# Both expert layers as seven block products instead of eight, over 1024 slots

## The edit

The 4096 slots are taken in four rounds of 1024. In each round both layers are a 2 x 2 block product in Strassen's form (the variant with shared sums): seven products of half size, where eight were, in the order 1, 2, 6, 7, 5, 3, 4 for the second layer.

- The sums of weight blocks are made once, by VectorE, in 16 chunks in the 32 logits steps (`mix_w`), four operations of 128 x 1024 each; the chunks are loaded through GpSimd's queue and written to HBM, blocks and sums (`store_prep`).
- The weights no longer stay in SBUF: 15 units a round, 8 of 128 x 7168 and 7 of 128 x 8192 bf16, are streamed through a ring of four (`load_unit`).
- The sums of the slots' blocks are four VectorE operations a round (`mix_x13`, `mix_x24`).
- In the first layer a group is 7 products of four matmuls. ScalarE and VectorE copy and add partial results between them (`copy_4`, `copy_2`, `sum_11`, `sum_22`, `sum_21`); products of one group are interleaved with those of the next.
- GpSimd makes the sums of the hidden blocks, 16 operations of 128 x 2048 bf16 a round (`mix_h1` to `mix_h4`); TensorE waits for pieces of them (`mix_ok`).
- The slot maximum's transposes move from the second expert round to the end of the dispatch stage.

```diff
+ORD2 = (1, 2, 6, 7, 5, 3, 4)
...
+        prep = [reg_f[:, i * 8192:i * 8192 + UW] for i in range(2)]
+
+        ring = [reg_f[:, 0:8192], reg_f[:, 8192:16384], reg_a[:, 0:8192], reg_s[:, 0:8192]]
+        h11, h12 = reg_h[:, 0:8192], reg_h[:, 8192:16384]
+        h21, h22 = xn_tm[:, 0:8192], xn_tm[:, 8192:16384]
+        hs1 = reg_a[:, 8192:16384]
+        x_b11, x_b21, x_b12, x_b22, x_t1, x_t2, x_t4 = [
+            xn_fm[:, i * 2048:(i + 1) * 2048] for i in range(7)]
+        s_1 = m_run[:, 0:512]
+        s_2 = [m_run[:, (1 + i) * 512:(2 + i) * 512] for i in range(2)]
+        s_4 = m_run[:, 1536:2048]
+        r_12 = [m_run[:, i * 512:(i + 1) * 512] for i in range(4)]
+        r_4 = [xn_fm[:, 14336 + i * 1024:14336 + (i + 1) * 1024].bitcast(F32) for i in range(2)]
+        p_stage = [reg_e[:, i * 2048:(i + 1) * 2048] for i in range(2)]
+        BA = (6, 7, 3, 1)
+        BB = (4, 2, 0, 5)
+
+        def lhs1(j, gi, pr, kk):
+            u = ring[j % 4]
+            c = {1: gi * 1024, 2: gi * 1024 + 512, 7: 2048 + gi * 1024, 4: 2048 + gi * 1024 + 512,
+                 5: 4096 + gi * 512, 6: 5120 + gi * 512, 3: 6144 + gi * 512}[pr] + kk * 128
+            return u[:, c:c + 128]
+
+        rhs1 = {1: x_b11, 2: x_b21, 3: x_b22, 4: x_t4, 5: x_t1, 6: x_t2, 7: x_b12}
+        lhs2 = {1: h11, 2: h12, 6: h11, 7: h21, 5: hs1, 3: h12, 4: h22}
+
...
+        def prep_step(c):
+            return 2 + (17 * c) // 10
+
...
+                def store_prep(c):
+                    e.wait_ge(pw_ok, 4 * c + 4)
+                    b = prep[c % 2]
+                    if c < 8:
+                        e.dma_start(dr["w1_s"][c], b).then_inc(pw_out[c % 2], 16)
+                    else:
+                        t0 = (c - 8) * 1024
+                        for i, n in enumerate((0, 3, 1, 5)):
+                            src = b[:, (i // 2) * 2048:(i // 2 + 1) * 2048].rearrange(
+                                "p (m h x) -> p m h x", m=2, h=2)[:, :, i % 2, :]
+                            e.dma_start(dr["w2_s"][n, :, t0:t0 + 1024].rearrange(
+                                "p (m x) -> p m x", m=2), src).then_inc(pw_out[c % 2], 16)
+                        e.dma_start(dr["w2_t"][:, :, t0:t0 + 1024].rearrange("n p x -> p n x"),
+                                    b[:, 4096:7168].rearrange("p (n x) -> p n x", n=3)
+                                    ).then_inc(pw_out[c % 2], 16)
+
...
+                def load_unit(u):
+                    k, j = u // 15, u % 15
+                    if u >= 4:
+                        kp, jp = (u - 4) // 15, (u - 4) % 15
+                        if jp < 8:
+                            e.wait_ge(h_mm, hm(4, 16 * kp + 2 * jp + 2))
+                        else:
+                            e.wait_ge(q_mm, qm(ORD2[jp - 8], 4 * kp + 4))
+                    if j < 8:
+                        e.dma_start(ring[u % 4][:, 0:UW], dr["w1_s"][j]).then_inc(u_in[u % 4], 16)
+                    else:
+                        e.dma_start(ring[u % 4], w2_unit(ORD2[j - 8])).then_inc(u_in[u % 4], 16)
+
...
+                def load_x(k):
+                    for i in range(2):
+                        e.dma_start(xn_fm[:, i * 4096:(i + 1) * 4096], dr["sl_sp"][2 * k + i]
+                                    ).then_inc(sl_in, 16)
+
...
+                def mix_h1(k, c):
+                    a, z = c * 2048, (c + 1) * 2048
+                    e.wait_ge(ha_ok, ha("12", 16 * k + 4 * c + 4))
+                    e.wait_ge(ha_ok, ha("22", 16 * k + 4 * c + 4))
+                    e.tensor_tensor(hs1[:, a:z], h21[:, a:z], h22[:, a:z], ALU.add
+                                    ).then_inc(mix_ok, 1)
+
+                def mix_h3(k, c):
+                    a, z = c * 2048, (c + 1) * 2048
+                    e.wait_ge(ha_ok, ha("11", 16 * k + 4 * c + 4))
+                    e.tensor_tensor(h21[:, a:z], h11[:, a:z], h21[:, a:z], ALU.subtract
+                                    ).then_inc(mix_ok, 1)
+
+                def mix_h2(k, c):
+                    a, z = c * 2048, (c + 1) * 2048
+                    if c == 0:
+                        e.wait_ge(q_mm, qm(1, 4 * k + 4))
+                        e.wait_ge(mix_ok, mx(1, 4 * k + 4))
+                    e.tensor_tensor(h11[:, a:z], hs1[:, a:z], h11[:, a:z], ALU.subtract
+                                    ).then_inc(mix_ok, 1)
+
+                def mix_h4(k, c):
+                    a, z = c * 2048, (c + 1) * 2048
+                    if c == 0:
+                        e.wait_ge(q_mm, qm(2, 4 * k + 4))
+                        e.wait_ge(mix_ok, mx(2, 4 * k + 4))
+                    e.tensor_tensor(h12[:, a:z], h12[:, a:z], h11[:, a:z], ALU.subtract
+                                    ).then_inc(mix_ok, 1)
+
...
+                def mix_late(k):
+                    mix_all(k, 3, 4)
+                    for c in range(4):
+                        mix_h2(k, c)
+                    for c in range(4):
+                        mix_h4(k, c)
+
+                for k in range(3):
+                    mix_all(k, 0, 3)
+                    e.wait_ge(h_mm, hm(4, 16 * (k + 1)))
+                    for i in range(2):
+                        e.wait_ge(sl_out[i], 16 * (k + 2))
+                    load_x(k + 1)
+                    mix_late(k)
+                    store_out(k, 2 * k, 0, 0, "p11")
+                    store_out(k, 2 * k + 1, 1, 1, "p22")
+                    store_out(k, 2 * k, 1, 0, "p12")
+                    store_out(k, 2 * k + 1, 0, 1, "p21")
...
-                def hidden(k, hc):
-                    u = HC * k + hc
-                    if k == 0 and hc % 8 == 0:
-                        e.wait_ge(w1_in[hc // 8], 64 if hc < 16 else 16)
-                    if hc == 0 and k >= 2:
-                        e.wait_ge(sl_in[k % 2], 16 * (k // 2))
-                    if hc == 0 and k < 2:
-                        e.wait_ge(d_ev, 56 + 8 * k)
-                    if u < 4:
-                        e.wait_ge(l_cp, 4 * SC - 3 + u)
-                    else:
-                        e.wait_ge(h_act, u - 3)
-                    for j in range(DJ):
-                        mm = e.matmul(bank[u % 4][:, 0:512], w1_at(hc, j),
-                                      sl[k % 2][:, j * 512:(j + 1) * 512],
-                                      start=(j == 0), stop=(j == DJ - 1))
+                def product1(k, g_, pr, bk, first):
+                    u = unit1(k, g_ // 2)
+                    for kk in range(4):
+                        mm = e.matmul(bank[bk][:, 0:512], lhs1(u, g_ % 2, pr, kk),
+                                      rhs1[pr][:, kk * 512:(kk + 1) * 512],
+                                      start=(first and kk == 0), stop=(kk == 3),
+                                      skip_group_check=not first)
                     mm.then_inc(h_mm, 1)
 
-                def expert_out(k, st):
-                    t = 4 * k + st
-                    if t == 4:
+                def hidden_a(k, g_):
+                    n = 16 * k + g_
+                    if g_ % 2 == 0:
+                        u = unit1(k, g_ // 2)
+                        e.wait_ge(u_in[u % 4], 16 * (u // 4 + 1))
+                    if g_ == 0:
+                        e.wait_ge(xt_ok, 4 * (k + 1))
+                    if k == 0 and g_ == 0:
                         e.wait_ge(rb_ev, 4)
-                    if t >= 2:
-                        e.wait_ge(p_ev, 2 * (t - 1))
-                    elif t == 0:
                         e.wait_ge(t_ev, 2 * SC)
-                    else:
                         e.wait_ge(d_ev, 64)
-                    for hc in range(HC):
-                        if st == 0:
-                            e.wait_ge(h_act, HC * k + hc + 1)
-                        if t == 0 and hc % 8 == 0:
-                            e.wait_ge(w2_in[hc // 8], 16)
-                        for half in range(2):
-                            mm = e.matmul(bank[4 + 2 * (t % 2) + half][:, 0:512],
-                                          reg_h[:, hc * 512 + st * 128:hc * 512 + (st + 1) * 128],
-                                          w2_at(hc, half), start=(hc == 0), stop=(hc == HC - 1))
-                    mm.then_inc(p_mm, 1)
+                    if g_ >= 3:
+                        e.wait_ge(ha_ok, ha("12", n - 2))
+                    elif k >= 1:
+                        if g_ == 1:
+                            e.wait_ge(q_ev, qe("p12", 4 * k))
+                        else:
+                            e.wait_ge(q_ev, qe("p21", 4 * k - (1 if g_ == 0 else 2)))
+                    product1(k, g_, 1, g_ % 3, True)
+                    if g_ >= 1:
+                        e.wait_ge(hs_ok, hs("11", n))
+                    elif k >= 1:
+                        e.wait_ge(q_ev, qe("p12", 4 * k - 1))
+                    product1(k, g_, 2, 3, True)
+
+                def hidden_b(k, g_):
+                    n = 16 * k + g_
+                    e.wait_ge(ha_ok, ha("c2", n + 1))
```

(241 more changed lines are left out.)

463 lines of the change are left out of this document (280 added, 183 removed).

## The computation

```python
h = _layernorm(x, axis=-1) * (1 + ca) + sa
x = x + ga * _L0_attn_ref(h, ...)
h = _layernorm(x, axis=-1) * (1 + cb) + sb
x = x + gb * _L0_ffn_ref(h, ...)

# _L0_ffn_ref: w1 is 1024 x 4096, w2 is 4096 x 1024
logits = jnp.einsum('bsd,etd->bset', xn, se)
dispatch = jax.nn.softmax(logits, axis=1)
slots = jnp.einsum('bsd,bset->betd', xn, dispatch)
h = jax.nn.gelu(slots @ w1, approximate=False)
processed = h @ w2
combine = jax.nn.softmax(logits.reshape(b, s, e * t), axis=-1)
out = jnp.einsum('bnd,bsn->bsd', processed.reshape(b, e * t, d), combine)
```

## The kernel as it stood

| What | Value |
|---|---|
| Time, median of 3 runs (lowest, highest) | 1983.26 us (1980.65, 1985.17) |
| Span of the profiled execution, slowest core | 1983.6 us |
| TensorE busy | 1847.4 us (93%) |
| VectorE busy / ScalarE busy | 741.6 us (37%) / 567.3 us (29%) |
| GpSimd busy | 157.1 us (8%) |
| GELU, 128x512 from PSUM, ScalarE | 597 ns each, 256 of them |
| Gating, 128x512 from PSUM, VectorE | 686 ns each |
| DMA traffic, mean | 214.35 MB, 108 GB/s |
| Granted TensorE clock, mean of the core | 0.983 |
| Clock by 40 slices, in tenths | `9998999789999999999999999999999999999999` |

### One profiled run, no edit

The page is one execution under the profiler, slowest core; times in us unless marked ns, Lnnn a source line. Parts: engine busy times, 40 slices in busy tenths (PEclk is TensorE's granted clock), DMA queues, the critical chain, the costliest instruction groups (busy, mean ns, idle before and its releaser), DMA issues.

```text
span 1983.6 us, 24738 instructions; the slowest of 8 cores (1969.1 to 1983.6 us)
## 1 busy us (share of the span) xinstructions
PE 1847.4 (93%) x9490; PEld 863.6 (44%) x9490; DVE 741.6 (37%) x898; ACT 567.3 (29%) x875; POOL 157.1 (8%) x178
## 2 busy tenths in 40 slices
PE   2797886789999999999999999999999999999997
PEld 1353443334444444444444444444444444444443
DVE  1565687466565555400100000000000010269993
ACT  1242577544444343221120303021120203213330
POOL 2014454000000000000000000000000000000000
PEclk9998999789999999999999999999999999999999
DMA  9964226686666674630001000000001003377741
GB/s 168 222 136 75 99 107 180 143 206 184 169 179 181 172 197 132 191 128 11 32 1 43 1 16 27 11 32 12 32 6 38 1 21 128 107 235 255 234 146 64
DMA packets 69346, 214.35 MB, mean 108 GB/s; under 512 B 5616, under 2 KB 34672, under 8 KB 59888
## 3 DMA queue, kind: packets, MB, share of 16 engines
q1 hardware_dynamic: 53600, 145.64, 20.9%
q0 software_dynamic: 15632, 67.13, 17.9%
HBM read 194.94 MB, written 76.55 MB: 137 GB/s over the span
## 4 chain that ended last, share of the span: by engine, by line
PE 76%; DMA 2%; DVE 1%; issue 1%; ACT 0%; DVEq 0%; SPq 0%; POOL 0%; ACTq 0%; POOLq 0%
PE bank L1227 22%; PE bank L1248 22%; PE bank L1208 11%; PE bank L1183 10%; PE bank L1284 9%; PE bank L1195 1%; DMA xn_tm<-L_sp 1%; DMA rm_rep<-slot_embeds 1%; DVE z_sl L1413 1%; ACT reg_h L1525 0%; PE bank L1265 0%; SPq L1123 0%; PE bank L1294 0%; DVE reg_a L1377 0%; DVE xn_tm L1406 0%
## 5 line engine op out<-in xcount | busy, mean ns | idle before, releaser
L1566 ACT ACTIVATE reg_h<-bank 128x512 bf16<-128x512 f32 x256 | 152.8, 597 | 719.4 <-PE bank L1227 719.4
L1398 DVE TENSOR_TENSOR reg_e<-bank,gb_rep 128x512 bf16<-128x512 f32 x56 | 36.1, 686 | 690.3 <-PE bank L1248 690.3
L1183 PE MATMUL bank<-xn_fm,reg_h 128*128 128x512 bf16 x1024 | 232.3, 386 | 10.7 <-ACT reg_h L1525 8.5
L1248 PE MATMUL bank<-reg_a,reg_h 128*128 128x512 bf16 x1024 | 226.2, 379 | 0.0
L1248 PE MATMUL bank<-xn_tm,reg_h 128*128 128x512 bf16 x1024 | 226.2, 379 | 0.0
L1208 PE MATMUL bank<-reg_a,xn_tm 128*128 128x512 bf16 x1024 | 225.7, 379 | 0.5 <-DVE reg_s L1387 0.5
L1227 PE MATMUL bank<-reg_s,reg_f 128*128 128x512 bf16 x1024 | 222.6, 379 | 0.2 <-DVE reg_s L1387 0.2
L1227 PE MATMUL bank<-reg_s,xn_fm 128*128 128x512 bf16 x1024 | 222.5, 379 | 0.0
L1183 PEld LDWEIGHTS bank<-xn_fm,reg_h 128*128 128x128 bf16 x1024 | 101.5, 99 | 135.5 <-issue 19.2
L1227 PEld LDWEIGHTS bank<-reg_s,xn_fm 128*128 128x128 bf16 x1024 | 100.0, 98 | 121.3 <-issue 0.6
L1248 PEld LDWEIGHTS bank<-reg_a,reg_h 128*128 128x128 bf16 x1024 | 100.3, 98 | 120.7
(11 more groups left out here) (179 smaller groups left out, 1641.3 us busy)
## 6 DMA issues: line engine op xcount, KB each, us to landing
L_sp<-reg_h SPq DMA_DIRECT2D x32, 1024.0 KB, 8.8
xn_tm<-L_sp SPq DMA_DIRECT2D x20, 1024.0 KB, 12.6
xr<-x SPq DMA_DIRECT2D x32, 512.0 KB, 4.6
rm_rep<-slot_embeds SPq DMA_DIRECT2D x28, 512.0 KB, 9.8
w_bf<-w POOLq DMA_DIRECT2D x24, 512.0 KB, 8.5
x_sp<-xr SPq DMA_DIRECT2D x16, 512.0 KB, 2.6
reg_h<-se_t POOLq DMA_DIRECT2D x8, 1024.0 KB, 12.3
reg_a<-x_sp POOLq DMA_DIRECT2D x16, 512.0 KB, 7.2
```

The source lines that it names most:

```text
L1183: mm = e.matmul(bank[nb][:, 0:512], se_g[(i // 4) % 2][:, c:c + 128], xn_fm[:, j * N + nb * 512:j * N + (nb + 1) * 512], start=(j == 0), s ...
L1248: mm = e.matmul(bank[4 + 2 * (t % 2) + half][:, 0:512], reg_h[:, hc * 512 + st * 128:hc * 512 + (st + 1) * 128], w2_at(hc, half), start=(h ...
L1566: e.activation(reg_h[:, hc * 512:(hc + 1) * 512], bank[u % 4][:, 0:512], AF.Gelu).then_inc(h_act, 1)
```

## Expected

TensorE was taken to set the time where the change acts: 1983.3 - 112.2 + 10 (first steps) + 12 (waits in the rounds) is about 1893 us, taken as 1889 as part of the waits may hide; range 1870 to 1925.

## On the chip

Change in run time: -4.9%.

The change makes the kernel faster. The ratio of its time to the time before is 0.9506, with a 95% interval of 0.9488 to 0.9524: 1884.74 and 1885.73 us against 1980.65 to 1986.92 us. The forecast was 1889 us, 94 us less; the profiled executions lie 100.4 us apart (1983.6 and 1883.2 us).

What follows compares the result with a forecast made beforehand.

Steps and rivals of the forecast that it cites:

- The main cause: Expert layers: seven block products for eight leave 3,584 of 4,096 matmuls, so 897.5 / 8 = 112.2 us come off.
- The chain between the products of a group: First layer: per group TensorE 6.1 us, ScalarE six operations near 0.6, VectorE four near 0.69; about 1 us slack.
- GpSimd's four sums ahead of product 6 of the second layer: Second layer: four pieces of about 4.2 us, 17 us against a window of 16.6; charged 1 us per round.
- The charge of 10 us in the first logits steps: First logits steps: VectorE nearly full, weight sums about 4.6 us a chunk, first loads perhaps late; 10 us charged.
- The charge of 2 us a round for starting the layers and turning between rounds: Expert rounds: starting the layers and turning between rounds adds 2 us each round, within some 12 us in all.
- The weight stream: Expert layers: 117 MB in about 785 us, 150 GB/s, where the combine stage moved 243 GB/s.
- The forecast's way to about 2070 us: Weight stream: eight cores get only 120 GB/s each, 117 MB take 980 us instead of 785; slower given 0.07.
- The expectation of 180 us for the doubled stream: Each weight unit loaded twice: 240 us a round in place of 194.5, about 180 us more, 2065 us.
- The combine stage: Stage after the expert layers: forecast to stay as it is.
- 4 us that the forecast took off because waits may hide: Final sum: about 1893 us taken as 1889, as part of the waits may hide.

## Afterwards

### Why the forecast of 1889 us was right, and which of its terms were not

**The main cause.** The kernel is faster because TensorE makes 3,584 matmuls in the expert layers instead of 4,096. At 0.2159 us each that is 110.5 us, and the layers became 105.6 us shorter (884.1 to 778.4 us). With 256 matmuls put back into the first layer alone, the layers took 55.2 us longer, and with 256 put back into the second alone 50.3 us, which is 55.3 less the 4.9 us of gaps that went away. Together that is 105.5 of the 105.6 us. The forecast took 112.2 us, an eighth of the layers' busy time in the profile before; each merged stretch in it counts the depth of the pipeline at its end, and the pace between starts (6.91 us for 32) is the better figure.

**The chain between the products of a group had room.** In the first layer ScalarE and VectorE copy and add partial results between a group's seven products. The forecast counted 6.1 us of TensorE against four operations near 0.69 us on VectorE and six near 0.6 us on ScalarE, with about 1 us to spare in the waits. No wait of TensorE on either engine was seen inside a group, and the 256 matmuls put there cost their full time.

**GpSimd's four sums ahead of product 6 of the second layer: the size held, in part by luck.** The forecast was 17 us of work in a window of 16.6 us, charged at 1 us a round though the two differ by 0.4. In the first three rounds the four operations took 17.0 us and TensorE waited 0.95, 0.96 and 0.96 us; it waited 1.39 us in the fourth. But an operation of GpSimd takes 4.06 us and not the 4.2 forecast. The first two did, and the third and fourth took 4.51 and 4.50 us, in turns with VectorE's gating, which the forecast did not have:

```profile
977.36 4.06 POOL L1304 TENSOR_TENSOR reg_h<-reg_a,reg_h 128x2048 bf16<-128x2048 bf16 x1
985.85 4.50 POOL L1304 TENSOR_TENSOR reg_h<-reg_a,reg_h 128x2048 bf16<-128x2048 bf16 x1
```

That is 0.9 us a round, nearly the whole wait; four at 4.06 would have just met the window. This is an estimate from these rows, as no run moved the gating alone. In the fourth round the four took 16.1 us, but began 1.3 us later in the round. With the sums moved to VectorE, which takes 1.22 us for what takes GpSimd 4.06 us, the layers took 4.9 us less.

**The charge of 10 us in the first logits steps: the step that failed.** VectorE makes the sums of weight blocks there. The forecast took an operation of 1,024 bf16 elements on VectorE at half the row maximum's time, about 1.15 us, and let the excess fall on the path. The operations took 0.69 us, a chunk 2.8 us, in steps where VectorE waited for ScalarE anyway, and TensorE's two large waits there stayed at 8.8 us (8.5 before). The row that was used to price it was a reduction in f32, another operation and another type. The page "VectorE: DVE Perf Modes" of the Trainium skill, in its perf-mode table, gives two-input operations in bf16 twice the f32 rate, 1224 ns for 2,048 elements; this case's trace agrees, with 1219 to 1225 ns. What the weight preparation did cost was not in the forecast: it filled the DMA engines (share 1.01 at 500 to 600 us, 0.69 before), the slot embeddings' loads held ScalarE for 50.3 us instead of 1.3, and 2.5 us of it reached TensorE on the profiled core, nothing on five of the eight. That the weight chunks delayed those loads is read from the traces, and not shown by a run.

**The charge of 2 us a round for starting the layers and turning between rounds, 8 us: a step that failed too.** TensorE waited 1.0 us once, at the start, for the last slots, and at no turn: the gaps of successive rounds lie 194.5 us apart, and 896 matmuls at 0.2158 us and the 1.1 us that one gap costs make 194.5.

**The weight stream.** It was forecast to need 150 GB/s and not to matter. It ran at 171 to 178 GB/s with the other traffic, TensorE never waited for it, and only with twice the loads did the kernel become 64 us slower. The forecast's way to about 2070 us, eight cores getting 120 GB/s each, did not come: with twice the loads each of the eight moved 299 to 301 GB/s over 750 us. (By its own terms, 195 us more than 1889, it would have been 2084; nothing in the rows gave the 120.) The expectation of 180 us for the doubled stream was wrong, as it added up landing times of single loads, which overlap when more than one is under way.

**The combine stage.** It was forecast to stay as it was, and between the two profiled cores it did (228.7 and 228.6 us). On four other cores it was 4.3 us longer, as VectorE's first sum over the combine weights now starts behind its last gating and TensorE waits 2.3 to 2.4 us for it and then goes on for some matmuls at the lower clock level (24 took 6.9 us instead of 5.2 on core 1). The slowest core before had such a wait already.

So the mechanism held, and part of the closeness is terms that cancel. The charges of 10 and 8 us were 14.9 us too high together: 3.1 us was found for both, the 1.0 us at the start and 1.1 us from comparing two different cores included. Against that stand 4 us that the forecast took off because waits may hide, with no row behind it, 1.7 us too much gain, 0.9 us too little for GpSimd's gaps, and 2.1 us behind the layers that it did not have. That leaves 94.2 us less forecast, where 100.4 us came between the profiles.

### What to carry to other kernels

When one engine works without a gap, work taken off it is worth its pace between starts, and the forecast then is a list of places where the new side work can make it wait: price each with a row of the same operation and type, and set it against the window that the order of work leaves. A kernel that spends seven eighths of the matmuls pays in other currencies; here VectorE got 365 us more, GpSimd 285 us and DMA 136 MB, and nearly all of it fitted into idle time. Look also at what the new work shares: transfers that filled the DMA engines made another load late, GpSimd and VectorE slowed each other in SBUF, and VectorE's last gating moved the first sum of the next stage. None of the three was in the forecast. And compare core by core: the slowest core before and after need not be the same one, and between the two the longer combine stage didn't show.

### What was not expected of the hardware

While GpSimd worked through two-input operations in SBUF, VectorE's operations with both inputs in SBUF took 3.93 us instead of 0.69 (128x512 f32) and 5.08 instead of 1.22 us (128x2048 bf16). That is 3.2 and 3.9 us on top, a little less than one GpSimd operation (4.06 to 5.03 us in that stretch); those with an input in PSUM kept their 0.68 us, and with GpSimd's sums moved away all were short again. In the first three rounds the two took turns, one operation each, as the timeline of VectorE in the changed kernel shows:

```profile
977.57 4.40 DVE L1750 TENSOR_TENSOR reg_e<-m_run,gb_rep 128x512 bf16<-128x512 f32 x1
981.89 0.67 DVE L1744 TENSOR_TENSOR m_run<-m_run,bank 128x512 f32<-128x512 f32 x1
982.67 3.77 DVE L1750 TENSOR_TENSOR reg_e<-m_run,gb_rep 128x512 bf16<-128x512 f32 x1
986.36 0.68 DVE L1744 TENSOR_TENSOR m_run<-m_run,bank 128x512 f32<-128x512 f32 x1
```

and GpSimd at the same time:

```profile
973.35 17.00 POOL L1304 TENSOR_TENSOR reg_h<-reg_a,reg_h 128x2048 bf16<-128x2048 bf16 x4 [0.71 <-PE bank L1525]
990.49 18.80 POOL L1312 TENSOR_TENSOR reg_h<-reg_h 128x2048 bf16<-128x2048 bf16 x4
```

The page "SBUF — State Buffer" of the Trainium skill, under "SBUF: two separate sides", says that VectorE and GpSimd share a pair of ports under an exclusive lock for the whole instruction, and that a VectorE operation with two SBUF inputs takes it when the GpSimd operation reads SBUF. The trace agrees, with the 3.93 and 5.08 us above. The turns were not always even: in the last round one of VectorE's operations took 13.77 us, the length of three of GpSimd's and more. What VectorE did at that time, gating and the sums of the next round's slots, had room. GpSimd's four sums ahead of product 6 had none, and their 0.9 us a round reached TensorE. VectorE's sums inside the first layer's groups read PSUM and were not held.
